# Attention projections and in-chunk recurrence scores issued as 64-row matmul pairs, two chunks at a time

## What was changed

In the projections q, k, rq, rk and f1, each matmul reads only the 64 rows that hold its tokens, and the 64 weight rows that are not zero; even and odd follow each other in the two row halves. In the recurrence, the scores inside a chunk become two matmuls of 64 rows and 256 columns, with heads 0 and 1 in one row half and heads 2 and 3 in the other, into two banks. The loop goes by pairs of chunks: scores of two chunks of both sequences, then the values of the pair before. VectorE masks two chunks of one sequence in two instructions behind one wait; intra has two buffers, one in probs as before and one in elu. The pieces of the next iteration's norm stand behind the pairs instead of between single chunks.

```diff
--- before.py
+++ after.py
@@ -1055,8 +1055,9 @@
         mx = s.sb("mx", [P, PT, TILES2, 2, 2, 2])
         cut_sc = s.sb("cut_sc", [P, HEADS, P])
         probs = s.sb("probs", [P, RP, 2, 2, 2, P])
-        intra = probs[:].rearrange("p r b i h t -> p (r b i h t)")[:, 0:4 * HEADS * P].rearrange(
-            "p (r h t) -> p r h t", r=4, h=HEADS)
+        intra = [probs[:].rearrange("p r b i h t -> p (r b i h t)")[:, 0:4 * HEADS * P].rearrange(
+            "p (q c h t) -> p q c h t", q=2, c=2, h=HEADS),
+                 elu[:].rearrange("p q r (h t) -> p q r h t", h=HEADS)]
         oc = rT[:, 0].rearrange("p (g i) t -> p g i t", g=2)
         den = s.sb("den", [P, 2, 2, HEADS])
         state = s.sb("state", [P, 2, PT, VW])
@@ -1266,8 +1267,9 @@
 
             def turned_times(q, xT, name, r, n, sem, cols=slice(0, P)):
                 w = PACK[name + "eo"[r]]
-                pe.matmul(bank(q, n), W[:, w.start + cols.start:w.start + cols.stop],
-                          xT[:, q].rearrange("p a t -> p (a t)"), start=True, stop=True).then_inc(SQ[q][sem], 1)
+                half = slice(C * r, C * r + C)
+                pe.matmul(bank(q, n), W[half, w.start + cols.start:w.start + cols.stop],
+                          xT[half, q].rearrange("p a t -> p (a t)"), start=True, stop=True).then_inc(SQ[q][sem], 1)
 
             def times(q, xT, name, n, sem, also=None):
                 w = PACK[name]
@@ -1459,33 +1461,40 @@
                         last = pe.matmul(bank(q, 2)[:, c * VW:(c + 1) * VW], rk[:, q, c, :], rv[:, q, c * VW:(c + 1) * VW],
                                          start=True, stop=True)
                     last.then_inc(S["kv_ps"], 1)
-                for c in range(PT + 2):
+                for m in range(PAIRS + 1):
                     for q, S in both:
-                        if c == 0:
+                        if m == PAIRS:
+                            continue
+                        if m == 0:
                             pe.wait_ge(S["q_spread"], HEADS * b + HEADS)
-                        if c < PT:
-                            if c >= 2:
-                                pe.wait_ge(S["ia_ready"], PT * b + c - 1)
-                            pe.matmul(bank(q, c % 2), tile_of(q, 1, c), BD[:, q, c].rearrange("p h t -> p (h t)"),
-                                      start=True, stop=True).then_inc(S["ia_ps"], 1)
-                        if c < 2:
+                        else:
+                            pe.wait_ge(S["ia_ready"], PAIRS * b + m)
+                        for c in (2 * m, 2 * m + 1):
+                            for r in range(2):
+                                half = slice(2 * HP * r, 2 * HP * (r + 1))
+                                last = pe.matmul(bank(q, r)[:, c % 2 * 2 * P:(c % 2 + 1) * 2 * P], tile_of(q, 1, c)[half],
+                                                 BD[half, q, c, 2 * r:2 * r + 2, :].rearrange("p h t -> p (h t)"),
+                                                 start=True, stop=True)
+                        last.then_inc(S["ia_ps"], 1)
+                    for q, S in both:
+                        if m == 0:
                             continue
-                        d = c - 2
-                        if d == 0:
+                        pe.wait_ge(S["ia_ready"], PAIRS * b + m)
+                        if m == 1:
                             pe.wait_ge(S["state_ready"], b + 1)
-                        if d >= 2:
-                            pe.wait_ge(S["r_ready"], PT * b + d - 1)
-                        dst = out_heads(bank(q, 2 + d % 2))
-                        pe.wait_ge(S["ia_ready"], PT * b + d + 1)
-                        for h_ in range(HEADS):
-                            at = d * VW + h_ * (DH + 1)
-                            last = pe.matmul(dst[:, h_, 0:VN], intra[:, (2 * d + q) % 4, h_, :], rv[:, q, at:at + VN],
-                                             start=h_ == 0, stop=d == 0 and h_ == HEADS - 1)
-                        if d:
-                            last = pe.matmul(dst[:, :, 0:DH + 1], tile_of(q, 0, d),
-                                             state[:, q, d, :].rearrange("p (h n) -> p h n", h=HEADS),
-                                             start=False, stop=True)
-                        last.then_inc(S["ro_ps"], 1)
+                        for d in (2 * m - 2, 2 * m - 1):
+                            if d >= 2:
+                                pe.wait_ge(S["r_ready"], PT * b + d - 1)
+                            dst = out_heads(bank(q, 2 + d % 2))
+                            for h_ in range(HEADS):
+                                at = d * VW + h_ * (DH + 1)
+                                last = pe.matmul(dst[:, h_, 0:VN], intra[(m - 1) % 2][:, q, d % 2, h_, :], rv[:, q, at:at + VN],
+                                                 start=h_ == 0, stop=d == 0 and h_ == HEADS - 1)
+                            if d:
+                                last = pe.matmul(dst[:, :, 0:DH + 1], tile_of(q, 0, d),
+                                                 state[:, q, d, :].rearrange("p (h n) -> p h n", h=HEADS),
+                                                 start=False, stop=True)
+                            last.then_inc(S["ro_ps"], 1)
                 for q, S in both:
                     wait_apart(pe, S["r_ready"], PT * b + PT, G["apart"])
                     for a in range(PAIRS):
@@ -1890,26 +1899,31 @@
                             taken[0] += 1
                         else:
                             then(ins)
-                ones = K[:, MASKS["ones"]].unsqueeze(1).to_broadcast([P, HEADS, P])
-                for c in range(PT + 3):
-                    if c in (2, 4):
-                        q = c // 2 - 1
-                        dve.wait_ge(SQ[q]["t_in"], 16 * b + 32)
-                        variance(q, t)
-                    elif c in (5, 6):
-                        normed(c - 5, h, 5 * b + 4).then_inc(SQ[c - 5]["h_ready"], 1)
+                for m in range(PAIRS + 1):
                     for q, S in both:
-                        if c < PT:
-                            dve.wait_ge(S["ia_ps"], PT * b + c + 1)
-                            if c >= 2:
-                                dve.wait_ge(S["ro_ps"], PT * b + c - 1)
-                            dve.tensor_tensor(intra[:, (2 * c + q) % 4], bank(q, c % 2).rearrange("p (h t) -> p h t", h=HEADS), ones,
-                                              ALU.mult).then_inc(S["ia_ready"], 1)
-                        if c >= 3:
-                            d = c - 3
+                        if m == PAIRS:
+                            continue
+                        dve.wait_ge(S["ia_ps"], PAIRS * b + m + 1)
+                        if m >= 2:
+                            dve.wait_ge(S["ro_ps"], PT * b + 2 * m - 2)
+                        src = ps[:, 4 * q:4 * q + 2, :].rearrange("p r (c x) -> p r c x", c=2)
+                        for c in range(2):
+                            ins = dve.tensor_tensor(intra[m % 2][:, q, c].rearrange("p (r h) t -> p r h t", r=2),
+                                                    src[:, :, c].rearrange("p r (h t) -> p r h t", t=P),
+                                                    K[:, MASKS["ones"]].unsqueeze(1).unsqueeze(1).to_broadcast([P, 2, 2, P]),
+                                                    ALU.mult)
+                        ins.then_inc(S["ia_ready"], 1)
+                    for q, S in both:
+                        for d in (2 * m - 2, 2 * m - 1) if m else ():
                             dve.wait_ge(S["ro_ps"], PT * b + d + 1)
                             normalised(r_out[:, q, d, :], out_heads(bank(q, 2 + d % 2)), den[:, q, d % 2, :],
                                        REC_EPS).then_inc(S["r_ready"], 1)
+                    if m in (1, 2):
+                        q = m - 1
+                        dve.wait_ge(SQ[q]["t_in"], 16 * b + 32)
+                        variance(q, t)
+                    elif m in (3, 4):
+                        normed(m - 3, h, 5 * b + 4).then_inc(SQ[m - 3]["h_ready"], 1)
                 for q, S in both:
                     residual(q, "seq_ps", 2)
                     variance(q, x)
```

## The computation

```python
def _L1_attn_ref(x, ...):                       # x: (16, 1024, 64), all float32
    q, k, v = jnp.split(x @ qkv_w + qkv_b, 3, axis=-1)        # 4 heads of 16
    ...                                         # causal softmax attention, o_w
    parallel_repr = layer_norm(x + attn_out, ln1_g, ln1_b)
    seq = linear_recurrence(parallel_repr, ...)
    seq_repr = layer_norm(parallel_repr + seq, ln2_g, ln2_b)
    gate = jax.nn.sigmoid(jnp.concatenate([parallel_repr, seq_repr], -1) @ cg_w + cg_b)
    merged = gate * parallel_repr + (1.0 - gate) * seq_repr
    ffn = jax.nn.gelu(merged @ ffn_w1 + ffn_b1, approximate=False) @ ffn_w2 + ffn_b2
    return layer_norm(merged + ffn, ln3_g, ln3_b)

def linear_recurrence(x, ...):
    Q = elu(x @ rq_w + rq_b) + 1
    K = elu(x @ rk_w + rk_b) + 1
    V = x @ rv_w + rv_b
    S, Z = cumsum(K V^T over tokens), cumsum(K over tokens)   # per head
    out = (Q . S) / (Q . Z + 1e-6)
    return out @ ro_w + ro_b
```

## The kernel as it stood

| | |
|---|---|
| device time, median of 3 runs | 5328.97 us (5322.12 to 5331.88) |
| the profiled execution | 5352.6 us, span 5350.8 us |
| PE (matmul) busy | 3926.0 us, 73% |
| PEld (weight load) busy | 2402.4 us, 45% |
| DVE (VectorE) busy | 3064.8 us, 57% |
| ACT (ScalarE) busy | 1624.7 us, 30% |
| POOL (GpSimd) busy | 1137.1 us, 21% |
| granted TensorE clock, mean | 0.814 of full |

### One profiled run, no edit

One profiled execution on the slowest core, in us unless ns is written; L12 is line 12 of the kernel. 1 busy time (PEld: TensorE's weight loads), 2 busy tenths in 40 slices (PEclk: granted clock), 3 DMA queues, 4 the chain that ended last, 5 costly groups with the idle time before them and its releaser, 6 DMA issues. The chain is left out here.

```text
span 5350.8 us, 105339 instructions
## 1 busy us (share of the span) xinstructions
PE 3926.0 (73%) x39792; PEld 2402.4 (45%) x39792; DVE 3064.8 (57%) x7767; ACT 1624.7 (30%) x2710; POOL 1137.1 (21%) x1736
## 2 busy tenths in 40 slices
PE   7874776878676378787877777777878618899881
PEld 5864665857565133434443443535353412333220
DVE  2278679485974027575666665665757534444443
ACT  2223223232323003232323324232323204444440
POOL 2000001010100012323232414132332432333330
PEclk9876676767665689798988888898979859999995
DMA  3100000101000220000000000000000002222224
GB/s 144 49 10 2 10 10 3 18 3 18 3 11 6 81 81 5 13 5 13 5 13 5 13 5 12 2 11 7 7 11 5 13 24 77 71 71 68 68 65 130
DMA packets 223650, 156.17 MB, mean 29 GB/s; under 512 B 168688, under 2 KB 190079, under 8 KB 222248
## 3 DMA queue, kind: packets, MB, share of 16 engines
q1 hardware_dynamic: 199020, 114.14, 8.3%
q0 software_dynamic: 20736, 27.45, 1.6%
q10 hardware_dynamic: 3456, 8.39, 0.4%
HBM read 102.74 MB, written 47.70 MB: 28 GB/s over the span
## 5 line engine op out<-in xcount | busy, mean ns | idle before, releaser
L2246 DVE TENSOR_TENSOR moe_hid<-moe_act,moe_ps 114x512 f32<-114x512 f32 x432 | 296.1, 685 | 479.4 <-ACT moe_act L2161 479.4
L2103 PE MATMUL moe_ps<-moe_xT,moe_W 64*114 64x512 f32 x1728 | 465.3, 625 | 80.8 <-DVE moe_hid L2246 69.4
L1575 ACT ACTIVATE attn_probs<-attn_ps 128x1024 f32<-128x1024 f32 x320 | 299.7, 939 | 501.3 <-PE attn_ps L1306 499.1
L1306 PE MATMUL attn_ps<-attn_q2BD,attn_qk 64*128 64x512 f32 (+1 forms) x1280 | 342.9, 611 | 129.6 <-DVE attn_mx L1821 83.3
L660 POOL MEMSET orth_A<- 32x48 f32 (+1 forms) x800 | 104.2, 130 | 1475.4 <-PE orth_ps L511 1442.4
L2264 POOL DMA_INDIRECT returned<-moe_y,moe_reply x288 | 275.6, 957 | 593.6 <-DVE moe_y L2235 515.5
L1293 PE MATMUL attn_ps<-attn_BD,attn_qk 64*128 64x512 f32 (+1 forms) x1280 | 355.7, 645 | 29.5 <-DVE attn_BD L1809 18.5
L1220 POOL TENSOR_TENSOR attn_probs<-attn_probs,attn_K 128x512 f32<-128x512 f32 x128 | 170.5, 1346 | 896.6 <-ACT attn_probs L1575 896.4
L2161 ACT ACTIVATE moe_act<-moe_ps 114x512 f32<-114x512 f32 x432 | 258.0, 597 | 283.8 <-PE moe_ps L2103 282.1
L1206 POOL DMA_INDIRECT sent<-attn_parcel,attn_place_i x288 | 287.2, 997 | 133.6 <-issue 83.8
L580 PE MATMUL orth_ps<-orth_tap,orth_Wt 32*128 32x58 f32 x5120 | 240.2, 358 | 60.6 <-DVE orth_E L775 36.6
(11 more groups left out here) (290 smaller groups left out, 7767.3 us busy)
## 6 DMA issues: line engine op xcount, KB each, us to landing
moe_W<-w SPq DMA_DIRECT2D x72, 342.0 KB
moe_W<-w SPq DMA_DIRECT2D x72, 171.0 KB
moe_x<-sent SPq DMA_DIRECT2D x72, 130.0 KB
sum_got<-returned SPq DMA_DIRECT2D x16, 512.0 KB, 3.4
dft_tab<-dft SPq DMA_DIRECT2D x1, 4640.0 KB, 22.3
spectrum<-dft_spec SPq DMA_DIRECT2D x5, 928.0 KB, 3.6
orth_E<-spectrum SPq DMA_DIRECT2D x20, 232.0 KB
idft_zf<-filtered SPq DMA_DIRECT2D x1, 4640.0 KB
```

The lines of the kernel that those rows point to most:

```text
L1306: last = pe.matmul(pair_banks("score", n)[:, r, late * 2 * P:4 * P], tile_of(q, 1, j)[half], q2BD[half, (TILES2 * q + t) % 2, late:2, :, : ...
L1575: act.activation(probs[:, u % RP, :, late:2].rearrange("p b i h t -> p b (i h t)"), pair_banks("score", u)[:, :, late * 2 * P:4 * P], ACT.Exp,
L2103: last = pe.matmul(ps[0:EHC, 2 * (c % 2) + w, :], W13[half, j % RING, c * EHC:(c + 1) * EHC], xT[half, j % 2, :], start=True, stop=True)
L2246: dve.tensor_tensor(hid[:, j % 2, c, :], act1[:, c % 2, :], ps[0:EHC, 2 * (c % 2) + 1, :], ALU.mult).then_inc(S["hid_done"], 1)
```

## On the chip

The kernel now needs 0.94% less time.

The changed kernel takes 5281.74 us (median of 4 runs, 5274.45 to 5288.14), beside 5330.43 us before in the same comparison. The ratio is 0.9906 with a 95% interval of 0.9882 to 0.993: about 49 us or 0.9% faster, where 90 us had been forecast. Its profiled execution took 5274.45 us.

The account below looks back on a forecast made before the run. TensorE was taken to end last mostly, ScalarE to limit rq and rk, and VectorE's work to stay in the recurrence. Savings of 12 us an iteration, 96 over eight, less a little, gave 5240 us, between 5212 and 5272.

Parts of the forecast that it names:

- Two 64-row products run side by side, in the time of one of 128 rows: Projections and scores: a 64-row pair does two 128-row products' work in one's time; projection sets fall to 4 to 4.7 us.
- f1, where nearly all of the saving was to come out: f1 projection: 3.8 us saved, because the next product can start on the first sequence while the second is still evicted.
- q and k, 2.9 us: q and k projections: 2.9 us saved, since ScalarE's and VectorE's evictions come closer behind.
- rq and rk, 2.3 us with ScalarE as the limit: rq and rk projections: ScalarE's functions repeat every 1.14 us, eight banks need 9.1 us, so 2.3 us saved.
- The softmax stretch, which the sum had at nothing: Attention's softmax stage: the prediction names no gain or loss there; its savings are in the projections and the recurrence.
- The recurrence, 3 us an iteration: Recurrence: sixteen score products shrink, some 7 us together, but VectorE's work stays; stage stops at about 32 us, 3 less.
- the 96 that the sum gave: Whole attention loop: savings of 12 us an iteration, 96 us over eight, before a little was taken off.
- The rival that was named: Recurrence: TensorE waits for four maskings and a variance each pair step, 50 instead of 35 us, 5377 us; slower: chance 0.04.

Follow-up runs that it names:

- whole products: Changed kernel, loop by pairs kept, but each chunk's scores as one product of 128 rows and 512 columns again: 5271.91 us, ratio 0.9871.

## Review

### Why the prediction was wrong in size

The direction was right, and the projections are the cause of the measured gain of 49 us, where 90 had been forecast. With the five projections as row halves and the recurrence left as it was, the kernel took 5279.13 us, 0.9879 of the time before (0.985 to 0.9907). The whole change took 5281.74 us and is at 0.9906 (0.9882 to 0.993). The rest of the change, the scores as row halves and the loop by pairs of chunks, added nothing that the times show.

- **Two 64-row products run side by side, in the time of one of 128 rows: right.** Sixteen records of a projection set, one for q and k, one for rq and rk and one for f1, fell from 8.07, 9.22 and 9.33 us to 5.68, 5.75 and 5.44, and the scores of four chunks take 2.00 us at full clock. The Trainium skill says in TensorE: Matmul & The Clock Gate, section Part 3: Packing small matmuls — row/col tiling, that matmuls in different row tiles of the array overlap; the trace agrees. They fell by less than half in time because more of the shorter set lies at the low clock: the granted clock of the stage from q and k to the softmax was 0.80 of full instead of 0.92, and over the set of f1 0.67 instead of 0.75. Time multiplied by granted clock did halve there, from 9.33 x 0.75 = 7.0 us to 5.44 x 0.67 = 3.6.
- **f1, where nearly all of the saving was to come out, 3.8 us an iteration: right,** 9.15 to 5.39 us.
- **q and k, 2.9 us; rq and rk, 2.3 us with ScalarE as the limit: somewhat too much.** Measured 2.5 and 1.55. ScalarE's limit of 1.14 us a bank is there: in the iteration read, from its first to its last exponential it took 8.54 us instead of 10.44, 1.9 us less and not 2.3, and one of them still waited 0.40 us for TensorE.
- **The softmax stretch, which the sum had at nothing: 1.2 us longer.** The code is the same. In the same 50 us of it the granted clock was 0.97 before and 0.92 after, and TensorE busy for 42.03 and 43.22 us. The windows of before and of after (busy PE, PEld, DVE, ACT, POOL; clock; DMA):

```profile
2323.70:2373.70 50.00, 42.03 (x268) 16.29 (x266) 39.15 (x72) 20.05 (x33) 15.62 (x14) 0.97 0.05 12
```

```profile
2290.00:2340.00 50.00, 43.22 (x264) 16.71 (x264) 39.15 (x72) 20.05 (x33) 15.63 (x14) 0.92 0.05 11
```

  From the softmax to the turn of pr it was 162.3 us before and 163.5 with the change; the other kernels with the same projections had 163.2 to 164.4. That the clock is lower is measured. Why it is lower in that stretch was not settled.
- **The recurrence, 3 us an iteration: this is the step that failed.** Measured 0.2 us (34.28 to 34.04), 22 of the 47 us by which the whole gain fell short of the 96 that the sum gave; the softmax stretch is 10 more, rq and rk 6, q and k 3, and the traces show about 7 us more gain than the medians. The prediction took TensorE's busy time and VectorE's busy time as two bounds and assumed that the stage would settle between them, and it left the clock out. The 0.2 us are a sum of three steps: with the projections alone the recurrence took 35.2 us, since the clock rises later at its front; with the loop by pairs as well, 33.5; with the scores as row halves on top, which is the whole change, 34.0. The halves were to bring the gain and cost 0.6 us. What happened has two parts. In them a pair step is the work on two chunks of both sequences, the front is what lies ahead of the first values, and the end is the stretch from the last set of scores to the turn of the result.

First, the steps of the loop. With whole products a pair step takes TensorE 7.90 us, and VectorE 7.72 us when a variance stands in it, so VectorE's work is hidden. Row halves shorten TensorE's step to 6.54 us, and then VectorE is the slower one. TensorE waits 1.56 us ahead of the last values.

Second, the clock. Behind that wait the granted clock fell, from 1.00 to 0.69 in the mean of the last 8.5 us, and the values of the last four chunks took 6.98 us instead of 4.46. That is 1.56 + 2.52 = 4.1 us in all, of which the shorter scores gave back about 1.2. At the front, the eight shortened score products ran wholly at half clock, 1.2 GHz (3.79 and 3.78 us for two sets of four) with a 0.72 us wait between them, where eight whole products, sixteen records without a wait, took 9.47 us, not far above twice the 3.65 us that eight records take at full clock: the clock rose among them. So the front took 8.0 us with halves and 9.2 without, and they brought 1.2 us instead of 3.4 (eight times 0.43). In the middle they brought 1.1 us. Together 2.3 us were gained, and 2.9 us lost at the end, against whole products in the same loop, which took 33.5 us and gave 5271.91 us for the kernel.

The runs bear both parts out. With the two variances of the next iteration's norm moved out of the loop, into VectorE's idle time ahead of it, with no change to the work, the end fell from 15.3 to 10.9 us, the recurrence to 31.1 us, which is the 3 us of the prediction, and the kernel to 5256.82 us (0.9838 of before, 0.9811 to 0.9866). In that kernel, whole products instead of halves cost 2.4 us an iteration and gave 5273.65 us. With the variances left in place and two products whose result nobody reads put ahead of K V (the keys times the values, just ahead of the scores), K V and the front fell from 14.0 to 11.5 us and the kernel took 5245.24 us (0.9808, 0.9775 to 0.984). In two iterations of that kernel the clock stayed full behind the wait at the end, 1.57 us in both, and in the one read the last values took 4.49 us: the wait alone cost its own length, and the low clock the other 2.5 us. What kept the clock up in these two is open. Both edits together gave 5246.01 us (0.9831, 0.9806 to 0.9856), no better than the extra products alone: where K V then ran at full clock, TensorE waited 5.1 us for VectorE at the front. The Trainium skill says in TensorE: Matmul & The Clock Gate, section What's actually happening, that the throttled state is the default and activity releases it. In five of eight iterations the added products agree with it, K V taking 3.2 to 3.4 us instead of 5.7 to 6.1; in the other three K V ran at the low clock as before.

The rival that was named, a slower kernel because TensorE would wait for maskings and a variance in every step, had the right mechanism and the wrong size: it had the recurrence 15 us longer in each iteration, and TensorE waited 1.56 us once an iteration, ahead of the last values, beside 0.72 us at the front. The order by pairs in itself cost nothing: with whole products it took 33.5 us, against 35.2 in the single-chunk loop with the same projections.

A single-chunk loop with row halves was not tried. In the changed kernel the two halves write two banks, and a sequence has two banks for scores, so with that layout TensorE could write the next chunk's scores only behind VectorE's masking. What that would cost was not measured.

### What to carry to other kernels

Before shortening one engine's part of a software pipeline, a loop in which the engines work on different chunks at the same time, write down each engine's time for one step, the irregular pieces included, and not only its busy time over the stage: the gain ends where the next engine's longest step begins. If the new wait falls on TensorE, price the stretch behind it at half clock too, as the worse case: here 1.56 us of waiting cost 4.1 in every iteration of the changed kernel, but in two of eight iterations of the kernel with extra products the same wait left the clock full. It pays to move side work out of the steps first, into a wait that the engine has anyway, and to shorten TensorE's part then.

### What was not expected of the hardware

Work added to TensorE made the kernel faster. Two extra products an iteration, 1.9 us of records at full clock and 3.4 at half, in a wait of 3.47 us, took the kernel from 0.9906 to 0.9808 of the time before, of which the iterations of the trace show 24 us; K V then took 3.2 to 3.4 us instead of 5.7 to 6.1 in five of eight iterations. It isn't reliable: in three iterations of that run, and in six of eight with the variances moved as well, the extra products ran at full clock and were followed by 1.66 us of waiting, and the clock fell within the first microsecond of K V. The five are those in which the extra products ran at half clock, in one of them only in part, and K V followed without a wait.

Nor did the length of a wait tell what came behind it. In the changed kernel the clock fell behind 1.56 us of waiting in all eight iterations; with the extra products it stayed full behind the same wait in two of eight, and behind 2.51 us in four of five.
